# The last stage of a six-block transformer kernel: finishing the rows by expert slot instead of by token

**Profile.** The page is one execution under the profiler, slowest core; times in us unless marked ns, Lnnn a source line. Parts: engine busy times, 40 slices in busy tenths (PEclk is TensorE's granted clock), DMA queues, the critical chain, the costliest instruction groups (busy, mean ns, idle before and its releaser), DMA issues. The chain is left out here.

```text
span 1315.7 us, 27802 instructions
## 1 busy us (share of the span) xinstructions
PE 1144.4 (87%) x10990; PEld 808.9 (61%) x10990; DVE 850.5 (65%) x2188; ACT 607.7 (46%) x1838; POOL 267.6 (20%) x316
## 2 busy tenths in 40 slices
PE   6999988799999999999999798886987877697692
PEld 3566653466666666656566688885665655466692
DVE  4766646576767676767677468336877888655225
ACT  2454534354545454545454464223657778532000
POOL 2313213321212121212121100003021122302303
PEclk9999989899999999999999889875798999697796
DMA  6700000000000000000000321001320000192212
GB/s 209 196 1 1 1 1 1 1 1 1 1 1 1 1 1 1 1 1 1 1 1 1 143 83 67 2 3 36 101 83 25 1 2 1 33 373 84 91 48 63
DMA packets 32523, 54.86 MB, mean 42 GB/s; under 512 B 3247, under 2 KB 27308, under 8 KB 31388
## 3 DMA queue, kind: packets, MB, share of 16 engines
q1 hardware_dynamic: 30700, 50.34, 11.4%
q0 software_dynamic: 768, 1.84, 0.5%
q10 hardware_dynamic: 928, 0.92, 0.2%
HBM read 48.50 MB, written 4.59 MB: 40 GB/s over the span
## 5 line engine op out<-in xcount | busy, mean ns | idle before, releaser
L719 POOL TENSOR_TENSOR cross_rms<-cross_rms,minus_half 125x16 f32<-125x16 f32 (+1 forms) x40 | 116.0, 2901 | 346.9 <-DVE cross_rms L900 346.9
L940 PE MATMUL psum<-cross_w_kv,cross_xT 128*125 128x512 f32 x384 | 172.9, 594 | 0.0
L759 ACT ACTIVATE cross_P<-cross_P,cross_row_min 112x487 f32<-112x487 f32 x128 | 88.5, 693 | 109.2 <-DVE cross_row_min L855 109.2
L940 PEld LDWEIGHTS psum<-cross_w_kv,cross_xT 128*125 128x125 f32 x384 | 68.5, 188 | 70.5 <-issue 70.5
L871 DVE TENSOR_TENSOR cross_kn<-cross_kn,cross_rms 125x512 f32<-125x512 f32 (+1 forms) x80 | 51.7, 688 | 79.0 <-POOL cross_rms L719 79.0
L492 PE MATMUL psum<-rope_w_qkv,rope_xT 128*112 128x512 f32 x192 | 91.8, 615 | 4.9 <-DMA rope_w_qkv<-in_L_attn_w_qkv 2.7
L1898 ACT ACTIVATE over_P<-psum,over_minus_max 125x112 f32<-125x112 f32 x256 | 86.2, 371 | 0.0
L960 PEld LDWEIGHTS psum<-cross_kT,cross_qT 64*112 64x112 f32 x1024 | 59.5, 175 | 41.3 <-issue 38.6
L893 DVE COPY cross_kn<-psum 125x512 f32<-125x512 f32 (+1 forms) x80 | 54.2, 688 | 40.6 <-ACT cross_squares L783 40.6
L855 DVE CUSTOM_DVE_ANT_0 cross_P<-psum,cross_mask_bias 112x487 f32<-112x487 f32 x128 | 79.5, 656 | 0.3 <-issue 0.3
L783 ACT ACTIVATE cross_squares<-psum 125x512 f32<-125x512 f32 (+1 forms) x80 | 47.9, 598 | 63.6 <-PE psum L940 63.6
(11 more groups left out here) (310 smaller groups left out, 2436.9 us busy)
## 6 DMA issues: line engine op xcount, KB each, us to landing
moe_w<-in_w SPq DMA_DIRECT2D x10, 1024.0 KB, 12.4
moe_more_w<-in_w SPq DMA_DIRECT2D x6, 1024.0 KB, 13.2
rope_w_qkv<-in_L_attn_w_qkv SPq DMA_DIRECT2D x3, 1024.0 KB, 10.7
cross_ctx<-in_ctx SPq DMA_DIRECT2D x1, 3000.0 KB
over_ctx<-in_ctx SPq DMA_DIRECT2D x1, 3000.0 KB
cross_w_kv<-in_L_xattn_Wkv SPq DMA_DIRECT2D x1, 2048.0 KB
kron_b_up_then_router<-in_B_up SPq DMA_DIRECT2D x1, 2048.0 KB, 7.8
kron_a_up_then_a_down<-in_A_up SPq DMA_DIRECT2D x1, 2048.0 KB, 13.4
```

Source lines behind the costliest of these rows:

```text
L719: pool.tensor_tensor(ssq[0:n, m, 1, :], ssq[0:n, m, 0, :], env.minus_half[0:n, 0:H], ALU.pow).then_inc(s_rms, 1)
L759: act.activation(P[u % 4][:], P[u % 4][:], ACT.Exp, bias=low[:, u:u + 1], scale=-1.0, accum_out=sums[:, u:u + 1]).then_inc(s_exp, 1)
L940: last = pe.matmul(out[0:n, :], turned(m, seq)[:, k, 0:n], w[:, k, j * 512:(j + 1) * 512], start=k == 0, stop=k == KC - 1)
```

**Old kernel.**

| what | value |
|---|---|
| runs of before | 1314.81, 1326.12, 1325.95 us |
| median | 1325.95 us |
| profiled execution, time / span | 1317.5 / 1315.7 us |
| mean granted TensorE clock | 0.919 |
| busy: PE, DVE, ACT, POOL | 87%, 65%, 46%, 20% |
| PE busy, 1240 to 1290 us | 10.00 of each 10 us |
| PE busy, 1300 to 1316 us | 0.00 of 16 us |
| DVE busy, 1300 to 1316 us | 12.44 of 16 us |

**Reference program.**

```python
y1 = _ln(x + _mha(x, ...), ln1_g, ln1_b)
# _moe(y1): S = 896 tokens, E = 8, cap = 112
gates = softmax(xf @ wg);  idx = argmax(gates)
loc = place of the token among those of its expert
keep = loc < cap
slot = where(keep, idx * cap + loc, E * cap)
disp = zeros((E * cap, D)).at[slot].set(xf, mode='drop')
h = einsum('ecd,edf->ecf', disp, w1) + b1
y = einsum('ecf,efd->ecd', h, w2) + b2
moe = where(keep, gate_val * y[slot], 0.0)
y2 = _ln(y1 + moe, ln2_g, ln2_b)
return x + y2
```

**Change tried.** The stream tile gets two more columns, the gate's value and 896 minus the token's number, and each token's x with these two is scattered to the token's slot in a second buffer, which is zeroed in an earlier stage. The gate is now only the reciprocal of the sum of exponentials. Every block of tokens is first normalized as if no expert had added to it (`plain`) and stored to the result. The x rows come back by slot (`along`); each expert's rows are added, normalized and scaled in the slot order and scattered to their tokens in the result, over the plain rows. An empty slot has 0 in its last column, so its target is 896, which is out of bounds and is not written. The addition of beta to x moves from after the scatters to between the first normalization's roots.

```diff
-        self.x = ctx.enter_context(nc.sbuf_tensor("x_stream", [T, B, D], F32))
+        self.x_along = ctx.enter_context(nc.sbuf_tensor("x_stream", [T, B, D + 2], F32))
+        self.x = self.x_along[:, :, 0:D]
...
+        FINISHED = {3: [0], 4: [1, 2], 5: [3, 4], 6: [5], 7: [6], 8: [7]}
...
         def _(sp):
...
+            sp.wait_ge(s_along_out, 16 * B)
             for i in range(2):
-                sp.wait_ge(s_rows_in[i], 16)
-            for e in range(E):
-                ring.wait_read(sp, ("y", e), 0)
-                sp.dma_start(env.slots[e * CAP:(e + 1) * CAP, :], ys[:, e, :]).then_inc(stored, 16)
+                half = slice(i * E // 2, (i + 1) * E // 2)
+                sp.dma_start(along[:, half, :], env.slots_along[0:E * CAP, :].rearrange("(e p) d -> p e d", p=CAP)[:, half, :])\
+                    .then_inc(s_along_in[i], 16)
             for b in range(B):
-                sp.wait_ge(s_end, b + 1)
-                sp.dma_start(out[b], env.x[:, b, :]).then_inc(stored, 16)
-            sp.wait_ge(stored, 16 * (E + B))
+                sp.wait_ge(s_plain, b + 1)
+                sp.dma_start(out[b], plain[0:T, b, :]).then_inc(stored, 16)
+            sp.wait_ge(stored, 16 * B)
+            sp.wait_ge(s_out, 16 * E)
...
         def _(pool):
...
+            add_shift(0)
             for b in range(B - 1):
                 inverse_roots(b, b + 1)
+                add_shift(b + 1)
             scatter(0)
             scatter(1)
             inverse_roots(B - 1, B)
             for b in range(2, B):
                 scatter(b)
+
+            pool.wait_ge(s_along, B + 2)
             for b in range(B):
-                pool.tensor_tensor(env.x[:, b, :], env.x[:, b, :], be2[:], ALU.add)
-            pool.wait_ge(stored, 16 * E)
+                scatter_along(b)
+            inverse_roots(PLAIN, PLAIN + 4)
+            inverse_roots(PLAIN + 4, PLAIN + B)
             for e in range(E):
-                ring.wait_read(pool, ("dT", e), 0)
-            for b in range(B):
-                if b >= 3:
-                    pool.wait_ge(s_res, B + b - 2)
-                gather(b)
-                if b == 6:
-                    inverse_roots(B, B + 4)
-            inverse_roots(B + 4, B + 7)
-            inverse_roots(B + 7, B + 8)
+                inverse_roots(EXPERT + e, EXPERT + e + 1)
+                if e == 0:
+                    pool.wait_ge(s_target, 1)
+                    pool.wait_ge(stored, 16 * B)
+                pool.wait_ge(s_end, e + 1)
+
+                pool.indirect_dma_start(out.rearrange("b t d -> (b t) d"),
+                                        bass.IndirectOffsetOnAxis(ap=target[0:CAP, e:e + 1], axis=0),
+                                        rows[:, e, :], None, bounds_check=B * T - 1, oob_is_err=False)\
+                    .then_inc(s_out, 16)
...
         def _(dve):
...
+            def begin_plain(b):
+                dve.wait_ge(s_y, b + 1)
+                statistics(PLAIN + b, env.y[:, b, :], g2[:], plain[0:T, b, :])
+
+            def finish_plain(b):
+                dve.wait_ge(s_along, B + 2)
+                scaled(PLAIN + b, plain[0:T, b, :], plain[0:T, b, :], env.x[:, b, :]).then_inc(s_plain, 1)
+
+            def add_expert(e):
+                ring.wait_read(dve, ("y", e), 0)
+                dve.scalar_tensor_tensor(rows[:, e, :], b2_sb[:, e, :], along[:, e, D:D + 1], rows[:, e, :],
+                                         ALU.mult, ALU.add).then_inc(s_ys, 1)
+                dve.wait_ge(s_ys, e + 1)
+                statistics(EXPERT + e, rows[:, e, :], g2[:], z[e % 2][:])
+
+            def finish(e):
+                scaled(EXPERT + e, rows[:, e, :], z[e % 2][:], along[:, e, 0:D]).then_inc(s_end, 1)
+
+            for b in range(5):
+                begin_plain(b)
 
             b1_at = env.column_at("b1")
             for e in range(E + 1):
...
                 if e >= 1:
+
                     src = ring.wait_full(dve, ("y", e - 1), 0)
-                    dve.tensor_tensor(ys[:, e - 1, :], src[0:CAP, 0:D], b2_sb[:, e - 1, :], ALU.add)\
+                    dve.tensor_tensor(b2_sb[:, e - 1, :], src[0:CAP, 0:D], b2_sb[:, e - 1, :], ALU.add)\
                         .then_inc(ring.free(("y", e - 1)), 1)
...
+                if e == 0:
+                    for b in range(5, B):
+                        begin_plain(b)
+                if e in (1, 2):
+                    for b in range(4 * e - 4, 4 * e):
+                        finish_plain(b)
+                if e == 2:
+                    for i in range(2):
+                        dve.wait_ge(s_along_in[i], 16)
+                    dve.tensor_scalar(target[0:CAP, :], along[:, :, D + 1], -1.0, float(B * T), ALU.mult, ALU.add)\
+                        .then_inc(s_target, 1)
+                for done in FINISHED.get(e, []):
+                    add_expert(done)
+                for done in FINISHED.get(e, []):
+                    finish(done)
```

More of the change, by code:

```diff
@@ L119, in __init__ @@
         self.slots = nc.dram_tensor("slots", (2 * B * T, D), F32).ap()
+        self.slots_along = nc.dram_tensor("slots_along", (2 * B * T, D + 2), F32).ap()
         self.slots_zeroed = ctx.enter_context(nc.semaphore("slots_zeroed"))
@@ L1832, in _ @@
                 .then_inc(env.slots_zeroed, 16)
-            sp.wait_ge(env.slots_zeroed, 16)
+            sp.dma_start(env.slots_along.rearrange("(p n) d -> p n d", p=T)[:, :, 0:D],
+                         zeros[:].rearrange("p (a d) -> p a d", a=1).to_broadcast([T, 2 * B, D]))\
+                .then_inc(env.slots_zeroed, 16)
+            sp.dma_start(env.slots_along.rearrange("(p n) d -> p n d", p=T)[:, :, D:D + 2],
+                         zeros[:, 0:2].rearrange("p (a d) -> p a d", a=1).to_broadcast([T, 2 * B, 2]))\
+                .then_inc(env.slots_zeroed, 16)
+            sp.wait_ge(env.slots_zeroed, 48)
         @block.gpsimd
@@ L2394, in phase_capacity_experts @@
         ones = sb("ones", [T, T])
-        yT = sb("yT", [128, KC, B, T])
+        plain = sb("plain", [128, B, D])
+        yT = plain[:].rearrange("p b d -> p (b d)")[:, 0:KC * B * T].rearrange("p (k b n) -> p k b n", k=KC, b=B)
         mx = sb("max", [T, B])
@@ L2401, in phase_capacity_experts @@
         ex = sb("exp", [T, B, E])
-        gate = sb("gate", [T, B, 3])
+        weight = sb("sum_of_exp", [T, B])
         loc = sb("loc", [T, B])
@@ L2409, in phase_capacity_experts @@
         hT = [sb(f"hT{i}", [128, FC, CAP]) for i in range(2)]
-        ys = sb("expert_out", [CAP, E, D])
-        stats = sb("stats", [T, 2 * B, 6])
-        mv = sb("mean_var", [T, 2 * B, 4])
+        along = sb("along", [CAP, E, D + 2])
+        target = sb("target", [128, E], U32)
+        stats = sb("stats", [T, 3 * B, 6])
+        mv = sb("mean_var", [T, 3 * B, 4])
         z = [sb(f"z{i}", [T, D]) for i in range(2)]
-        stored, s_end = sem("stored"), sem("end")
+        stored, s_plain, s_end, s_out = sem("stored"), sem("plain"), sem("end"), sem("out")
+        s_along, s_along_out, s_target = sem("along"), sem("along_out"), sem("target")
+        s_along_in = [sem(f"along_in{i}") for i in range(2)]
         chain = sem("routing_step")
@@ L2419, in phase_capacity_experts @@
         s_rows_in = [sem(f"rows_in{i}") for i in range(2)]
-        s_gathered = [sem(f"gathered{i}") for i in range(3)]
         s_res, s_stats, s_var, s_rstd, s_z, s_y = (sem(n) for n in ("res", "stats", "var", "rstd", "z", "y"))
+        s_ys = sem("expert_out")
+        PLAIN, EXPERT = B, 2 * B
+        FINISHED = {3: [0], 4: [1, 2], 5: [3, 4], 6: [5], 7: [6], 8: [7]}
         ROUNDS = [range(0, 6), range(6, B)]
@@ L2457, in _, with add_shift @@
             pool.memset(row[:], 0).then_inc(s_set, 1)
+            pool.memset(target[:], 0).then_inc(s_set, 1)
             pool.memset(ones[:], 1.0).then_inc(s_set, 1)
             pool.wait_ge(ahead.loaded, ahead.all)
-            pool.wait_ge(env.slots_zeroed, 16)
+            pool.wait_ge(env.slots_zeroed, 48)
+            def add_shift(b):
+                pool.tensor_tensor(env.x[:, b, :], env.x[:, b, :], be2[:], ALU.add).then_inc(s_along, 1)
             def inverse_roots(lo, hi):
@@ L2471, in scatter, with scatter_along @@
                                         env.y[:, b, :], None).then_inc(s_rows_out, 16)
[L2473 to L2476, removed]
+            def scatter_along(b):
+                pool.indirect_dma_start(env.slots_along, bass.IndirectOffsetOnAxis(ap=row[0:T, b:b + 1], axis=0),
+                                        env.x_along[:, b, :], None).then_inc(s_along_out, 16)
+            add_shift(0)
             for b in range(B - 1):
                 inverse_roots(b, b + 1)
+                add_shift(b + 1)
             scatter(0)
@@ L2529, in statistics @@
             def statistics(n, y, gamma, to):
-                dve.wait_ge(s_res, n + 1)
                 dve.bn_stats(stats[:, n, :], y).then_inc(s_stats, 1)
@@ L2587, in _ @@
             dve.wait_ge(ahead.loaded, ahead.all)
```

(14 more changed lines are left out.)

**Outcome.** Faster: a run takes 1.0% less time than it did.

The kernel after takes 1306.23 us, the median of 11 runs (1301.38 to 1315.88), where the kernel before took 1317.35 us (11 runs, 1313.78 to 1327.93). The ratio is 0.9899 with a 95% interval of 0.9867 to 0.9932, so it is faster by 1.0%, about 13 us; the two medians alone lie 11 us apart. Runs more than 1.5% above the fastest of the same kernel count as slow and stay out of every median and ratio in this document.

What follows compares the result with a forecast made beforehand. TensorE bounds the stage until the last product, then a 24.4 us tail follows. Ending 17 us earlier, less 1 us of TensorE time and 0.5 us for scatters, leaves 15 to 16 us: 1306 us, range 1297 to 1313 us.

Steps and rivals of the forecast that it cites:

- the main term: Behind the last product: only one expert's rows left, so the end comes near 1299 us, 17 us earlier.
- two outcomes: Whole kernel: earlier runs lie in groups at 1315 and 1326 us; the same saving gives 1299 or 1310 us.
- faster by over 1%: Whole kernel: the outcome of a time more than 1% shorter, chance 0.70.
- within 1%: Whole kernel: the outcome of a time within 1% of before, chance 0.26.
- a tail of 7.75 us: After the last product at 1291.25 us: bias addition, one expert's run, scatter and semaphores, ending near 1299 us.
- the run from adding the expert to the finished row: Tail: taken from before's last block, 1309.83 to 1313.07 us, 3.24 us with three other blocks' last steps inside.
- 3.9 us were counted: Tail's end: scatter with 0.94 us of GpSimd, about 2.5 us to landing, half a microsecond of semaphores.
- No TensorE time was lost, where 1 us was allowed: Beside the experts' matmuls: VectorE gets about 2.3 us per expert in about 7 us; 1 us of TensorE loss allowed.
- The load of x by slots: Ahead of the tail: queues behind two 6.4 us weight loads, lands about 1259 us, before VectorE's next product is needed.
- the one way in which the prediction saw the kernel end slower: At the third expert: load holds VectorE some 20 us beyond its slack, TensorE lacks inputs; about 1330 us, slower chance 0.04.
- The scatters of x beside the load of the y1 rows: Ahead of the experts: eight more scatters run while the experts' rows are loaded; 0.5 us allowed.
- The two groups of times: Whole kernel: earlier runs lie in two groups, 1315 and 1326 us.

**Why the prediction was right, and which terms were off.**

The forecast was 1306 us, 15 to 16 us less than before; 1306.23 us and about 13 us less by the ratio (11 us between the medians) were measured. The direction, the mechanism and the main term were right. That the time agrees to 0.2 us is luck: the forecast took the middle of two outcomes, from a before near 1315 or near 1326 us, and later runs put before at 1317.35 us; a gain forecast too large made up for a start that was too high. The ratio of 0.9899 also lies at the edge between "faster by over 1%" and "within 1%", and its interval (0.9867 to 0.9932) has room on both sides.

- **Main cause.** The time fell because only one of eight experts' rows is left to finish when TensorE stops. From the last product's end to the end of the program the kernel before took 24.4 us and the kernel after 7.9 us. With all eight experts finished behind the last product on the same new route, the tail was 27.1 us and the kernel took 1321.34 us, level with before; with two of them there, the tail was 11.7 us. The prediction set a tail of 7.75 us (1291.25 to 1299 us) against the 24.4, from the rows of the last block and of one scatter. Two errors in it nearly cancel: the run from adding the expert to the finished row was put at 3.24 us and took 2.74 us (1299.84 to 1302.58 us), and from there to the end 3.9 us were counted and 4.6 us measured.
- **The trip through memory is the smaller part.** The prediction did not split the gain. The kernel before without the stores and gathers of the expert rows had a tail of 19.4 us, so taking out the trip alone gives 5.0 us. On the new route the overlap is worth 19.2 us (27.1 less 7.9). The two don't add up to 16.6 us, because the new route brings a scatter for each expert, which counts when it comes late.
- **No TensorE time was lost, where 1 us was allowed.** VectorE's busy time beside the last seven experts' matmuls rose from 12.17 to 31.66 us, and that stretch took 53.54 us before and after, at the full granted clock. The prediction called VectorE nearly full at the later experts; it was busy for 59% of the stretch, and each next product found its input ready.
- **The load of x by slots came as forecast.** It was expected at about 1259 us. VectorE stood still 3.52 us for it, until 1265.80 us in an execution whose last product ended 8.1 us later than before (1299.35 against 1291.25), so at about 1257.7 us on the scale of before. TensorE did not wait behind it, so the one way in which the prediction saw the kernel end slower, a VectorE held up some 20 us too long by this load, did not come about.
- **The scatters of x beside the load of the y1 rows.** 0.5 us were allowed. The first load took 2.80 us before and 3.01 us after; in the two variants that finish eight or two experts late, which have the same scatters at the same place, it took 3.70 and 3.60 us. With the additions of beta put back ahead of these scatters, which then start after the load, it took 2.79 us. So they cost 0.2 to 0.9 us.
- **The step that failed is one that the sum left out.** The additions of beta to x moved into the first normalization, and the sum has no term for them. VectorE's scaling step beside them took 0.73 to 0.83 us in place of 0.48 us, and the stretch to the first scatter 25.2 us in place of 23.2 us. With the additions alone put back behind the scatters of the y1 rows, the steps took 0.48 us and the stretch 23.1 us. These 2.0 us are about as much as lies between the 15 to 16 us forecast and the 13.7 us by which the last stage became shorter.
- **The first expert's first layer.** The sum has no term for it either. It took 5.73 us before and 6.47 us after, and both began at the lower clock level (granted 0.50, 1.2 GHz) behind several us in which TensorE had little or nothing to do. Before, the granted clock stood at 0.50 for the first 4 us of the layer, after for the first 5 us. The three kernels with the additions inside the first normalization took 6.06 to 6.47 us for it, the three without took 5.73 to 5.80 us; with the additions alone put back it was 5.79 us. So some 0.3 to 0.7 us more seem to go with the place of the additions. Six executions don't show it for sure, and what made the clock rise later stays open.
- **The two groups of times.** The three runs known then lay at 1315 and 1326 us. The 11 runs of after fill the range from 1301.38 to 1315.88 us, with mean granted clocks of 0.914 to 0.927. That spread of 14 us is as large as the gain, and runs of the two kernels overlap (before went down to 1313.78 us), so only many runs or the cut of the last stage show it.

**What to carry to other kernels.**

When a kernel ends with a row of small steps on one engine, look for the order in which the last producer delivers, and finish each piece in that order while the producer still runs; the tail is then one piece's latency. Price the helper engine by whether its result is ready when the next matmul starts, and not by how full it is. Work that is moved to an idle engine need not be free if it runs beside the engine that sets the pace: compare the duration of the same instruction before and after (here 0.48 against 0.73 to 0.83 us).

**What the hardware showed that was not expected.**

GpSimd's addition holds up VectorE's operation with two inputs from SBUF, the core's on-chip memory. The timeline after has one such round:

```profile
1202.54 0.41 DVE L2574 TENSOR_TENSOR last_block_stream<-last_block_stream,psum 112x256 f32<-112x256 f32 x1
1203.00 0.72 POOL L2484 TENSOR_TENSOR x_stream<-x_stream,moe_ln_beta 112x256 f32<-112x256 f32 x1
1203.18 0.83 DVE L2570 SCALAR_TENSOR_TENSOR last_block_stream<-moe_z,moe_mean_var,mha_ln_beta 112x256 f32<-112x256 f32 x1 [0.22 <-POOL moe_mean_var L2488]
1203.93 0.41 DVE L2560 BATCH_NORM_STATS2 moe_stats<-last_block_stream 112x6 f32<-112x256 f32 x1
```

The addition started first and ends at 1203.72 us; the scaling step, which reads two tiles of SBUF, ends 0.29 us after that, and the step at 1200.75 us, beside an addition that ended at 1201.21 us, 0.27 us after it. All six such steps end 0.27 to 0.29 us after their addition: beside additions of 0.63 us they take 0.73 or 0.74 us, beside those of 0.72 us 0.82 or 0.83 us. The Trainium skill, page "SBUF — State Buffer", section "Who interferes with whom", says that a VectorE instruction with two SBUF inputs contends with a GpSimd instruction that reads SBUF, and that the second one to start waits for the first. The trace agrees, at 0.25 to 0.35 us a step; not the whole step waits, for alone it takes 0.48 us, more than the 0.27 to 0.29 us that are left behind the addition. One step does not fit the order: in the kernel with the additions put back late, a step that starts 0.38 us ahead of the first addition took 0.75 us as well, as far as the rough spans of GpSimd tell:

```profile
1227.01 0.75 DVE L2565 SCALAR_TENSOR_TENSOR moe_plain<-last_block_stream,moe_mean_var,moe_ln_gamma 112x256 f32<-112x256 f32 x1
1227.39 5.93 POOL L2484 TENSOR_TENSOR x_stream<-x_stream,moe_ln_beta 112x256 f32<-112x256 f32 x8
```

In that kernel VectorE's statistics step, which reads one tile, takes 0.41 us beside the additions and 0.42 us ahead of them. GpSimd's scatters do not do this: in the trace of after the plain normalization's step, which reads two tiles too, takes 0.47 us beside the scatters at 1231.11 and 1232.35 us.

The last scatter is dearer than its 0.98 us of GpSimd: from the end of the scaling step to the end of the span there are 4.6 us (1302.58 to 1307.2), more than half of the tail that is left. Of these 0.8 us pass before it starts, 2.6 us from there to its landing, and 1.2 us from the landing to the end.
